# Six of eight 128-row weight blocks in 2 MB tiles of 16 KB packets, the last 256 rows in units of 64

## The chip, the cores and the metric

The kernel runs on one core of a Trainium2 chip. The metric is the device time of one execution in microseconds (us); the engines are TensorE (PE, with its weight loads as PEld), VectorE (DVE), ScalarE (ACT), GpSimd (POOL) and SyncE (SP), which here issues nearly all DMAs.

## The reference

```
dW = einsum('i,ijk->jk', scale * wscale, wq.astype(f32)) + dot(scale, wzp)   # wq: 32 x 1024 x 1024 int32
W  = weight + dW                                                            # 1024 x 1024 f32
b  = bias + einsum('i,ij->j', scale * bscale, bq) + dot(scale, bzp)
out = x + einsum('bsi,oi->bso', x, W) + b                                   # x: 32 x 64 x 1024 f32
```

The 32 integer matrices wq are 134 MB; x and out are 8.4 MB each, weight is 4.2 MB. So 2048 tokens are multiplied by a 1024 x 1024 matrix W that is first summed from 32 scaled matrices. The residual x is had by adding the identity to W.

## The kernel before, in words

**Units.** W is made and used in 16 units of 64 output rows (`UNITS`, `H` = 64). A unit's share of wq comes in eight tiles of 1 MB (`NF` = 8, loop over `t` on L159 and L228). One tile holds the unit's 64 rows of four of the 32 matrices: partition p holds matrix a = p % 4 of the four (`F` = 4) and rows 2c and 2c + 1 with c = p // 4. So each partition receives 8 KB that are contiguous in memory.

**SP** first issues x in four DMAs of 2 MB, each with 16 KB that are contiguous per partition (L157), then tile after tile (L163) into a ring of five slots (`RING` = 5). Tile t waits until DVE has summed tile t - 5 (semaphore `summed`). Once in a unit it also loads the next unit's 64 rows of the f32 weight (256 KB) into every fourth partition of `stage` (L169), and at the end the output (L174, L177).

**POOL** adds ones to the diagonal in `stage` (L199). **DVE** scales and adds each tile into one of two halves of the buffer `W` (`W[:, u % 2, :]`, L244), the first tile of a unit onto `stage`. Unit u + 2 waits for `w_added` of unit u, since it takes the same half.

**PE**, for each unit: `add_w` (L289) sums the four partition groups, with a 0/1 matrix `fold` as weights, into PSUM; ACT takes that to `folded` with the zero point added (L422); `turn_w` transposes it (L298); ACT takes it to `WT` (L428). Then come the products: W's 64 columns are the stationary operand and 512 tokens move, two halves of the array side by side, 32 matmuls for 2048 tokens in two banks (L350). ACT adds the bias (L433), `turn_back` transposes the result (L305), and ACT copies it to `y` (L438). The order on PE is: the products of unit u; `add_w` of unit u + 1, which waits for its sum; then the transposes. In fp32 a matmul of 512 columns shows as two instructions.

**The end.** The last unit is cut finer: `keep_warm` (two matmuls on data of no use, L314, issued when the last but one tile is summed), `add_last` (L323), `turn_last` (L334), four quarters of products (L382), each transposed (L369), copied (L256) and stored (L177).

Of the kernel before, what the change touches and what calls it, by code (L numbers as in the profile page):

```python
# [20 lines left out]
def cond_linear_residual(nc: bass.Bass, x, scale, wq, wscale, bq, bscale, zp, weight, bias, out):  # L21
# [20 lines left out]
    with ctx:  # L42
# [6 lines left out]
        ring = sb("ring", [P, RING, SLOT], I32)  # L49
        xT = sb("xT", [P, KT, TOK])  # L50
        W = sb("W", [P, 2, SLOT])
        stage = sb("stage", [P, SLOT])
        folded = sb("folded", [P, BANK])
        WT = sb("WT", [P, 2, KT, H])
        yT = sb("yT", [P, 2, BANK])
        y = sb("y", [P, TT, OUT])
        ident = sb("ident", [P, P])
        pick = sb("pick", [P, F, G])
        fold = sb("fold", [P, G])
        group = sb("group", [P, F])  # L60
        scale_all = sb("scale_all", [P, N])
        wscale_all = sb("wscale_all", [P, N])
        zp_all = sb("zp_all", [P, N], I32)
        coef = sb("coef", [P, N])
        coef_f = sb("coef_f", [P, NF])
        zp_terms = sb("zp_terms", [P, N])
# [5 lines left out]
        b_col = sb("b_col", [P, UNITS])  # L72
# [5 lines left out]
        tile_loaded = [sem(f"tile_loaded{s}") for s in range(RING)]  # L78
        x_loaded = [sem(f"x_loaded{i}") for i in range(TT // X_TILE)]
        stage_loaded = sem("stage_loaded")  # L80
# [3 lines left out]
        stage_zeroed = sem("stage_zeroed")  # L84
        zeroed = sem("zeroed")
        picked = sem("picked")
        ident_ready = sem("ident_ready")
        resid_added = sem("resid_added")
# [7 lines left out]
        summed = sem("summed")  # L96
        w_added = sem("w_added")
# [4 lines left out]
        WT_ready = sem("WT_ready")  # L102
        bank_done = sem("bank_done")
# [8 lines left out]
        b_rows = W[0:N + 1, 1, 0:OUT]  # L112
        bq_rows = W[0:N, 1, OUT:2 * OUT].bitcast(I32)
# [4 lines left out]
        def y_bank(u, b):  # L118

            return y[:, 2 * b * QT:2 * (b + 1) * QT, u * H:(u + 1) * H].rearrange("p (h t) o -> p t h o", h=2)  # L120

        def bank(u, b):
            return u % 2 * PAIRS + b

        def as_bank(u, b):
            return acc[:, bank(u, b), :].rearrange("p (t h o) -> p t h o", h=2, o=H)


        def last_bank(q):
            return (bank(UNITS - 1, 0) + q) % Q  # L130
# [8 lines left out]
        def last_added(s):  # L139
            return turn[:, (UNITS - 1 + s) % 2, 0:BANK // 2]  # L140

        def last_folded(s):
            return folded[:, s * BANK // 2:(s + 1) * BANK // 2]

        def last_w_turned(s):
            return turn[:, 2 + (UNITS - 1 + s) % 2, 0:BANK // 2].rearrange("k (j r c) -> k j r c", r=2, c=G)

        def last_WT(s):
            return WT[:, (UNITS - 1) % 2, s * KT // 2:(s + 1) * KT // 2, :].rearrange("k j (c r) -> k j r c", r=2)

        def paired_rows(rows):
            return rows.rearrange("(c r) k -> c (r k)", r=2)

        @block.sync
        def _(sp):
            for i in range(TT // X_TILE):
                sp.dma_start(y[:, i * X_TILE:(i + 1) * X_TILE, :], x_rows[:, i * X_TILE:(i + 1) * X_TILE, :]  # L157
                             ).then_inc(x_loaded[i], 16)
            for t in range(UNITS * NF):  # L159
                u, i = t // NF, t % NF  # L160
                if t >= RING:
                    sp.wait_ge(summed, t - RING + 1)
                sp.dma_start(ring[:, t % RING, :],  # L163
                             wq[i:N:NF, u * H:(u + 1) * H, :].rearrange("a (c r) k -> c a (r k)", r=2)
                             ).then_inc(tile_loaded[t % RING], 16)
                if i == RING and u + 1 < UNITS:

                    sp.wait_ge(summed, u * NF + 1)
                    sp.dma_start(stage[0:P:F, :], paired_rows(weight[(u + 1) * H:(u + 2) * H, :])  # L169
                                 ).then_inc(stage_loaded, 16)  # L170


            sp.wait_ge(banks_free, (UNITS - 2) * PAIRS)
            sp.dma_start(out_rows[:, :, 0:(NB - 1) * P], y[:, :, 0:(NB - 1) * P]).then_inc(stored, 16)  # L174
            for q in range(Q):
                sp.wait_ge(banks_free, (UNITS - 1) * PAIRS + q + 1)
                sp.dma_start(out_rows[:, q * QT:(q + 1) * QT, (NB - 1) * P:],  # L177
                             y[:, q * QT:(q + 1) * QT, (NB - 1) * P:]).then_inc(stored, 16)
            sp.wait_ge(stored, 16 * (1 + Q))

        @block.gpsimd
        def _(pool):
            nc.gpsimd.memset(stage[:, :], 0.0).then_inc(stage_zeroed, 1)
            nc.gpsimd.memset(ident[:, :], 0.0).then_inc(zeroed, 1)
            nc.gpsimd.memset(pick[:, :, :], 0.0).then_inc(zeroed, 1)
# [7 lines left out]
            pool.wait_ge(picked, F)  # L193
            for u in range(UNITS):
                pool.wait_ge(stage_loaded, 16 * (u + 1))
                for r in range(2):
                    at = r * IN + u * H + r
                    diag = stage[:, at:at + H - 1:2]
                    nc.gpsimd.tensor_tensor(diag, diag, pick[:, 0, :], ALU.add).then_inc(resid_added, 1)  # L199

        @block.vector
        def _(dve):
            dve.wait_ge(picked, F)
            nc.vector.reduce_sum(fold[:, :], pick[:, :, :].rearrange("p a c -> p c a"), axis=AX.X).then_inc(setup, 1)
            nc.vector.reduce_sum(group[:, :], pick[:, :, :], axis=AX.X).then_inc(setup, 1)
            dve.wait_ge(coefs_loaded, 3 * 16)
            nc.vector.tensor_tensor(coef[:, :], scale_all[:, :], wscale_all[:, :], ALU.mult).then_inc(setup, 1)  # L207
            nc.vector.tensor_tensor(zp_terms[:, :], scale_all[:, :], zp_all[:, :], ALU.mult).then_inc(setup, 1)
# [3 lines left out]
            nc.vector.reduce_sum(zp_sum[:, :], zp_terms[:, :], axis=AX.X).then_inc(setup, 1)  # L212
# [5 lines left out]
            dve.wait_ge(coef_ready, F)  # L218

            def bias_rows():  # L220
# [4 lines left out]
                nc.vector.tensor_scalar(b_rows[0:N, :], bq_rows[:, :], bscale_col[:, 0:1], zp_colf[:, 0:1],  # L225
                                        ALU.mult, ALU.add).then_inc(b_rows_ready, 1)

            for t in range(UNITS * NF):  # L228
                u, i = t // NF, t % NF
                part = W[:, u % 2, :]  # L230
                if i == 0:
                    dve.wait_ge(resid_added, 2 * (u + 1))
                    if u == 1:

                        dve.wait_ge(b_done, 1)
                    if u >= 2:

                        dve.wait_ge(w_added, u - 1)
                if t == RING - 1:
                    bias_rows()  # L240
                dve.wait_ge(tile_loaded[t % RING], 16 * (t // RING + 1))  # L241
                if i:
                    dve.wait_ge(summed, t)  # L243
                nc.vector.scalar_tensor_tensor(  # L244
                    out=part, in0=ring[:, t % RING, :], scalar=coef_f[:, i:i + 1],
                    in1=part if i else stage[:, :], op0=ALU.mult, op1=ALU.add).then_inc(summed, 1)

            dve.wait_ge(w_added, UNITS + 1)
            dve.wait_ge(setup, 6)
            nc.vector.tensor_scalar(last_folded(1), last_added(1), zp_sum[:, 0:1], None, ALU.add).then_inc(half_folded, 1)  # L250
            dve.wait_ge(w_turned, UNITS + 1)
            nc.vector.tensor_copy(last_WT(1), last_w_turned(1)).then_inc(half_ready, 1)

            for q in range(Q):
                dve.wait_ge(y_turned, (UNITS - 1) * PAIRS + q + 1)
# [3 lines left out]
        def _(pe):  # L259
# [12 lines left out]
            for u in range(UNITS):  # L272
# [217 lines left out]
```

## Time and profile before

| what | before |
|---|---|
| median of 3 runs | 383.03 us (382.94 to 383.17) |
| the profiled execution's own time | 382.98 us |
| its span | 380.8 us |
| PE busy | 306.2 us (80%) |
| DVE busy | 306.4 us (80%) |
| ACT busy | 74.8 us (20%) |
| DMA moved | 155.63 MB, 409 GB/s in the mean |
| mean granted clock of TensorE | 0.928 |

The profiled execution's time is its span and 2.2 us around it, and it is within 0.05 us of the median. Busy shares are averages over the whole span and say nothing on which engine is waited for.

### The profile page before, as it was taken

Reading aid. Unit: us, or ns where it says so; the run is one execution under the profiler, and the core shown is the slowest. Engines: PE = TensorE matmul, PEld = TensorE weight load, DVE = VectorE, ACT = ScalarE, POOL = GpSimd, SP = SyncE. Lnnn points to the kernel's source line nnn. Section 1 sums busy time; section 2 is a strip of 40 time slices with the busy share of each in tenths; the row PEclk is TensorE's granted clock in tenths of the full one; section 3 lists DMA queues with packets and bytes.
Section 4 is the critical chain, followed back from the end, with each engine's and each line's share of the span. In section 5 each row is a group of like instructions: output and inputs, shape, how many; then the busy total and the mean of one; then the engine's idle time right before and its main releaser. Section 6 shows DMA issues by size and latency. Waiting matters only on the chain.

```text
span 380.8 us, 3916 instructions
## 1 busy us (share of the span) xinstructions
PE 306.2 (80%) x1612; PEld 126.1 (33%) x1612; DVE 306.4 (80%) x146; ACT 74.8 (20%) x114; POOL 33.1 (9%) x44
## 2 busy tenths in 40 slices
PE   0981349997979798897979797969789696969996
PEld 0870313333324242333333232314232232323363
DVE  0018998998999898989899998989898989989701
ACT  1682010301212121203030211202121203021210
POOL 3000002010020202020202001020202020100000
PEclk9997557998989989898989899999999999999999
DMA  7999999999999999999999999999999999999994
GB/s 253 432 383 422 423 420 422 422 420 420 422 420 421 422 421 422 422 419 424 419 420 421 421 422 421 421 422 419 422 419 422 423 419 422 421 422 422 417 409 134
DMA packets 24595, 155.63 MB, mean 409 GB/s; under 512 B 3041, under 2 KB 5089, under 8 KB 7170
## 3 DMA queue, kind: packets, MB, share of 16 engines
q1 hardware_dynamic: 23904, 154.94, 98.6%
q10 hardware_dynamic: 674, 0.45, 0.4%
q8 instruction: 13, 0.21, 0.2%
q14 instruction: 4, 0.03, 0.0%
HBM read 146.99 MB, written 8.39 MB: 408 GB/s over the span
## 4 chain that ended last, share of the span: by engine, by line
DMA 69%; DVE 23%; PE 5%; issue 1%; SPq 1%; DVEq 0%; ACT 0%; ACTq 0%
DMA ring<-_itok_Bx4096x_dram 69%; DVE W L244 23%; PE acc L382 4%; SPq L163 1%; SPq L157 1%; PE acc L369 0%; PE turn L323 0%; PE acc L305 0%; ACT yT L461 0%; PE turn L334 0%; DVE y L256 0%; DVEq L241 0%; DVEq L243 0%; DVE zp_colf L223 0%; DVE b_coef L222 0%
## 5 line engine op out<-in xcount | busy, mean ns | idle before, releaser
L244 DVE SCALAR_TENSOR_TENSOR W<-ring,coef_f,W 128x2048 f32<-128x2048 int32 x112 | 263.4, 2352 | 23.8 <-DMA ring<-_itok_Bx4096x_dram 13.3
L350 PE MATMUL acc<-xT,WT 128*64 128x512 f32 x960 | 212.0, 600 | 4.6 <-ACT WT L428 4.6
L350 PEld LDWEIGHTS acc<-xT,WT 128*64 128x64 f32 x960 | 68.8, 138 | 138.4 <-issue 131.2
L433 ACT ACTIVATE yT<-acc,b_col 128x512 f32<-128x512 f32 x30 | 20.6, 687 | 189.8 <-PE acc L350 189.8
L199 POOL TENSOR_TENSOR stage<-stage,pick 128x32 f32<-128x32 f32 x32 | 29.9, 954 | 299.8 <-DMA stage<-in_L_cond_weight_dram 299.8
L289 PE MATMUL turn<-W,fold 128*32 128x512 f32 x120 | 23.4, 862 | 40.5 <-DVE W L244 40.5
L244 DVE SCALAR_TENSOR_TENSOR W<-ring,coef_f,stage 128x2048 f32<-128x2048 int32 x16 | 37.6, 2352 | 11.6 <-DMA ring<-_itok_Bx4096x_dram 11.6
L267 PE MATMUL turn<-ident,y 128*128 128x128 f32 x128 | 17.9, 295 | 11.6 <-DMA y<-in_x_dram 10.8
L305 PE MATMUL acc<-ident,yT 128*128 128x128 f32 x120 | 22.7, 321 | 0.0
L305 PEld LDWEIGHTS acc<-ident,yT 128*128 128x128 f32 x120 | 16.3, 165 | 18.5 <-issue 17.6
L422 ACT ACTIVATE folded<-turn,zp_sum 128x512 f32<-128x512 f32 x15 | 10.3, 687 | 54.2 <-PE turn L289 54.2
L289 PEld LDWEIGHTS turn<-W,fold 128*32 128x32 f32 x120 | 2.6, 119 | 52.8 <-DVE W L244 45.7
L267 PEld LDWEIGHTS turn<-ident,y 128*128 128x128 f32 x128 | 15.4, 152 | 13.9 <-issue 9.8
L411 ACT COPY xT<-turn 128x1024 f32<-128x1024 f32 x16 | 15.8, 1013 | 6.8 <-PE turn L267 6.5
L438 ACT COPY y<-acc 128x512 f32<-128x512 f32 x30 | 16.2, 600 | 0.0
L382 PE MATMUL acc<-xT,WT 128*64 128x256 f32 x128 | 14.5, 381 | 0.0
L298 PE MATMUL turn<-ident,folded 128*128 128x128 f32 x60 | 12.6, 348 | 2.2 <-ACT folded L422 2.2
L256 DVE COPY y<-acc 128x256 f32<-128x256 f32 x4 | 1.7, 425 | 14.8 <-PE acc L369 14.8
L275 PE MATMUL acc<-b_coef,W 33*64 33x1 f32 x64 | 3.6, 243 | 11.4 <-DVE W L225 11.4
L207 DVE TENSOR_TENSOR coef<-scale_all,wscale_all 128x32 f32<-128x32 f32 x1 | 0.2, 195 | 15.4 <-DMA zp_all<-in__lenS_dram 15.4
L428 ACT COPY WT<-turn 128x512 f32<-128x512 f32 x15 | 9.4, 627 | 14.3 <-PE turn L298 14.3
L298 PEld LDWEIGHTS turn<-ident,folded 128*128 128x128 f32 x60 | 8.7, 182 | 6.6 <-ACT folded L422 6.0
(35 smaller groups left out, 31.8 us busy)
## 6 DMA issues: line engine op xcount, KB each, us to landing
ring<-_itok_Bx4096x_dram SPq DMA_DIRECT2D x128, 1024.0 KB, 10.6
y<-in_x_dram SPq DMA_DIRECT2D x4, 2048.0 KB, 15.8
out_dram<-y SPq DMA_DIRECT2D x1, 7168.0 KB, 25.4
stage<-in_L_cond_weight_dram SPq DMA_DIRECT2D x15, 256.0 KB, 10.0
out_dram<-y SPq DMA_DIRECT2D x4, 256.0 KB, 3.1
stage<-in_L_cond_weight_dram ACTq DMA_DIRECT2D x1, 256.0 KB, 19.6
W<-in_itok_Bx_dram ACTq DMA_DIRECT2D x1, 128.0 KB
scale_all<-in_condB_scale_dram ACTq DMA_DIRECT2D x1, 16.0 KB, 9.1
```

The lines of the kernel that those rows point to most:

```text
L199: nc.gpsimd.tensor_tensor(diag, diag, pick[:, 0, :], ALU.add).then_inc(resid_added, 1)
L244: nc.vector.scalar_tensor_tensor(out=part, in0=ring[:, t % RING, :], scalar=coef_f[:, i:i + 1], in1=part if i else stage[:, :], op0=ALU.mu ...
L267: mm = nc.tensor.transpose(x_turn(t)[:, k * P:(k + 1) * P], y[:, t, k * P:(k + 1) * P], ident[:, :])
L289: mm = nc.tensor.matmul(turn[j * G:(j + 1) * G, u % 2, :], fold[:, :], rows[:, j // 2, :, :], start=True, stop=True)
L298: mm = nc.tensor.transpose(turn[:, 2 + u % 2, m * P:(m + 1) * P], folded[:, m * P:(m + 1) * P], ident[:, :])
L305: mm = nc.tensor.transpose(acc[:, bank(u, b), t * P:(t + 1) * P], yT[:, b, t * P:(t + 1) * P], ident[:, :])
L350: mm = nc.tensor.matmul(acc[h * H:(h + 1) * H, bank(u, b), :], WT[:, u % 2, k, :], xT[:, k, at:at + BANK], start=(k == 0), stop=(k == KT - 1))
L382: mm = nc.tensor.matmul(acc[h * H:(h + 1) * H, last_bank(q), 0:BANK // 2], WT[:, (UNITS - 1) % 2, k, :], xT[:, k, at:at + BANK // 2], star ...
L411: nc.scalar.copy(xT[:, :, t * P:(t + 1) * P], x_turn(t).rearrange("k (j p) -> k j p", p=P)).then_inc(xT_ready, 1)
L422: nc.scalar.activation(folded[:, :], turn[:, u % 2, :], ACT.Identity, bias=zp_sum[:, 0:1]).then_inc(w_folded, 1)
L433: nc.scalar.activation(yT[:, b, :], acc[:, bank(u, b), :], ACT.Identity, bias=b_col[:, u:u + 1]).then_inc(yT_ready, 1)
L438: nc.scalar.copy(y_bank(u, b), as_bank(u, b)).then_inc(banks_free, 1)
```

## The change

The 1024 rows are split anew: six **blocks** of 128 rows (`BLOCKS` = 6) and then four **units** of 64 rows (`V` = 4).

- A block's tile is 2 MB: the block's 128 rows of four matrices, four rows and so 16 KB to a partition (`R` = 4). Eight tiles to a block, 48 in all (`TILES`). They go through a ring of three slots (`BIG` = 3): tile t waits for the sum of tile t - 3.
- DVE sums a block into the whole of `W` (128 x 4096), so blocks share one buffer; the first tile is a plain scaling (`tensor_scalar`, L309), and waits for `w_added` of the block before. The other seven are on L313.
- A block's 128 rows of weight come as they are into `wgt` (128 partitions, 4 KB each); POOL adds the identity; PE brings them in with eight matmuls (`add_wgt`, L371) into the PSUM banks into which `add_block` (L380, eight matmuls) then adds the sums. SP issues `wgt` behind the third tile of a block, when `wgt_read` says that the one before is read.
- The block's products are 32 matmuls with 128 columns stationary and 512 tokens moving, eight in each of four banks (L467). One buffer `yT` holds one bank's result; the transposes of a bank stand behind the products of the next bank.
- The four units work as before, in 1 MB tiles of 8 KB per partition in five half slots of the same memory (L228, L326), with `stage` in the sixth. The unit's first `turn_back` now stands right behind its products, since `yT` is single. `keep_warm`, `add_last`, `turn_last` and the quarters are kept.
- Several small setup tensors now lie in `W`, `WT` and `folded`. ACT's queue does not wait for a zeroed `stage` any more.

```diff
-            for t in range(UNITS * NF):
-                u, i = t // NF, t % NF
-                if t >= RING:
-                    sp.wait_ge(summed, t - RING + 1)
-                sp.dma_start(ring[:, t % RING, :],
-                             wq[i:N:NF, u * H:(u + 1) * H, :].rearrange("a (c r) k -> c a (r k)", r=2)
-                             ).then_inc(tile_loaded[t % RING], 16)
+            for t in range(TILES):
+                n, i = t // NF, t % NF
+                if t >= BIG:
+                    sp.wait_ge(summed, t - BIG + 1)
+                sp.dma_start(big_tile(t),
+                             wq[i:N:NF, n * P:(n + 1) * P, :].rearrange("a (c r) k -> c a (r k)", r=R)
+                             ).then_inc(tile_loaded[t % BIG], 16)
+                if n and i == BIG - 1:
+                    sp.wait_ge(wgt_read, n)
+                    sp.dma_start(wgt[:, :], weight[n * P:(n + 1) * P, :]).then_inc(wgt_loaded, 16)
...
+                sp.wait_ge(summed, TILES + s - RING + 1 if s >= RING else TILES - BIG + 1 + (s + 1) // 2)
+                sp.dma_start(small_tile(s), wq[i:N:NF, unit_rows(v), :].rearrange("a (c r) k -> c a (r k)", r=2)
+                             ).then_inc(small_loaded[s % RING], 16)
...
+            for t in range(TILES):
+                n, i = t // NF, t % NF
+                if t == BIG - 1:
+                    bias_rows()
+                if i == 0:
+                    if n:
+                        dve.wait_ge(w_added, halves_of(n))
+                    dve.wait_ge(tile_loaded[t % BIG], 16 * (t // BIG + 1))
+                    nc.vector.tensor_scalar(whole_W(), big_tile(t), coef_f[:, 0:1], None, ALU.mult).then_inc(summed, 1)
+                else:
...
+                    nc.vector.scalar_tensor_tensor(out=whole_W(), in0=big_tile(t), scalar=coef_f[:, i:i + 1],
+                                                   in1=whole_W(), op0=ALU.mult, op1=ALU.add).then_inc(summed, 1)
...
+            def add_wgt(n):
+                pe.wait_ge(resid_in_wgt, n + 1)
+                for h in range(2):
+                    if n:
+                        pe.wait_ge(w_folded, halves_of(n - 1) + h + 1)
+                    for j in range(R):
+                        mm = nc.tensor.matmul(turn[j * G:(j + 1) * G, h, :], ident[:, j:P:R],
+                                              wgt[:, h * BANK:(h + 1) * BANK], start=True, stop=False)
+                mm.then_inc(wgt_read, 1)
+
+            def add_block(n):
+                pe.wait_ge(summed, (n + 1) * NF)
+                for h in range(2):
+                    for j in range(R):
+                        at = j * IN + h * BANK
+                        mm = nc.tensor.matmul(turn[j * G:(j + 1) * G, h, :], fold[:, :], whole_W()[:, at:at + BANK],
+                                              start=False, stop=True)
+                    mm.then_inc(w_added, 1)
...
+                        mm = nc.tensor.matmul(acc[:, q, :], block_WT()[:, k, :], xT[:, k, q * BANK:(q + 1) * BANK],
+                                              start=(k == 0), stop=(k == KT - 1))
+                    mm.then_inc(bank_done, 1)
+                    if q:
+                        block_back(n, q - 1)
+                if n + 1 < BLOCKS:
+                    add_wgt(n + 1)
+                    block_back(n, Q - 1)
+                    add_block(n + 1)
+                    turn_block(n + 1)
+                else:
+                    add_w(0)
+                    block_back(n, Q - 1)
+                    turn_w(0)
```

On PE, before, one unit in the middle of the program runs as follows (L289 is `add_w`, L298 `turn_w`, L305 the transposes of the unit before, L350 the products):

```order
L289 MATMUL turn<-W,fold 32x512 x4
L305 MATMUL acc<-ident,yT 128x128 x4
L298 MATMUL turn<-ident,folded 128x128 x4
L305 MATMUL acc<-ident,yT 128x128 x4
L350 MATMUL acc<-xT,WT 64x512 x32
L289 MATMUL turn<-W,fold 32x512 x4
```

After, the same engine runs from the products of the sixth and last block (L467, with the transposes L397 of a bank behind the next bank) into unit 0 and to the sum of unit 1 (L408 is `add_w`, L416 `turn_w`, L491 the unit's products, L423 their transposes):

```order
L467 MATMUL acc<-xT,WT 128x512 x16
L397 MATMUL acc<-ident,yT 128x128 x4
L467 MATMUL acc<-xT,WT 128x512 x8
L397 MATMUL acc<-ident,yT 128x128 x4
L467 MATMUL acc<-xT,WT 128x512 x8
L397 MATMUL acc<-ident,yT 128x128 x4
L408 MATMUL turn<-W,fold 32x512 x4
L397 MATMUL acc<-ident,yT 128x128 x4
L416 MATMUL turn<-ident,folded 128x128 x4
L491 MATMUL acc<-xT,WT 64x512 x32
L423 MATMUL acc<-ident,yT 128x128 x4
L408 MATMUL turn<-W,fold 32x512 x4
```

Where there were 32 half-width matmuls between two sums, there are now 32 full-width ones ahead of the sum of unit 0, and 32 half-width ones ahead of that of each later unit.

The end of the program on PE, after: products of unit 2 (L491), `keep_warm` (L432), `add_last` (L441), `turn_last` (L452) and the first quarters (L522).

```order
L491 MATMUL acc<-xT,WT 64x512 x32
L423 MATMUL acc<-ident,yT 128x128 x4
L432 MATMUL acc<-xT 128x512 x2
L441 MATMUL turn<-W,fold 32x256 x8
L423 MATMUL acc<-ident,yT 128x128 x4
L452 MATMUL turn<-ident,folded 128x128 x4
L522 MATMUL acc<-xT,WT 64x256 x32
```

Before, the row of L423 ahead of `keep_warm` stood between `add_last` and `turn_last`, and the other one behind `turn_last`; everything else here is in the order of before.

## Rows read from the trace of the kernel before

**Rows 1.** The page: span, engines, the span in 40 slices

```profile
span 380.8 us, 3916 instructions
PE 306.2 (80%) x1612; PEld 126.1 (33%) x1612; DVE 306.4 (80%) x146; ACT 74.8 (20%) x114; POOL 33.1 (9%) x44
PEclk9997557998989989898989899999999999999999
DMA  7999999999999999999999999999999999999994
DMA packets 24595, 155.63 MB, mean 409 GB/s; under 512 B 3041, under 2 KB 5089, under 8 KB 7170
```

**Rows 2.** The page: the chain that ended last

```profile
DMA ring<-_itok_Bx4096x_dram 69%; DVE W L244 23%; PE acc L382 4%; SPq L163 1%; SPq L157 1%; PE acc L369 0%; PE turn L323 0%; PE acc L305 0%; ACT yT L461 0%; PE turn L334 0%; DVE y L256 0%; DVEq L241 0%; DVEq L243 0%; DVE zp_colf L223 0%; DVE b_coef L222 0%
```

**Rows 3.** Stretches: start:end, length, busy by engine, clock, DMA share, GB/s

```profile
10.00:20.00 10.00, 9.52 (x65) 8.38 (x65) 0.06 (x1) 6.92 (x7) 0.00 (x0) 1.00 1.02 432
60.00:340.00 280.00, 241.11 (x1155) 86.73 (x1152) 255.09 (x110) 48.85 (x80) 28.98 (x28) 0.95 1.01 421
```

**Rows 4.** Groups by line: DVE's, and PE's full-width matmul (busy us, mean ns)

```profile
L244 DVE SCALAR_TENSOR_TENSOR W<-ring,coef_f,W 128x2048 f32<-128x2048 int32 x112 | 263.4, 2352 | 23.8 <-DMA ring<-_itok_Bx4096x_dram 13.3
L215 DVE SCALAR_TENSOR_TENSOR coef_f<-coef,group,coef_f 128x8 f32<-128x8 f32 x3 | 0.7, 226 | 0.1
L225 DVE TENSOR_SCALAR W<-W,bscale_col,zp_colf 32x1024 f32<-32x1024 int32 x1 | 0.8, 799 | 0.0
L314 PE MATMUL acc<-xT 128*128 128x512 f32 x4 | 2.0, 618 | 0.2 <-DVE W L244 0.2
```

**Rows 5.** Timeline: the end of unit 11's sum on DVE

```profile
272.59 4.85 DVE L244 SCALAR_TENSOR_TENSOR W<-ring,coef_f,W 128x2048 f32<-128x2048 int32 x2 [1.56 <-DMA ring<-_itok_Bx4096x_dram]
277.67 2.35 DVE L244 SCALAR_TENSOR_TENSOR W<-ring,coef_f,stage 128x2048 f32<-128x2048 int32 x1 [0.23 <-DMA ring<-_itok_Bx4096x_dram]
```

**Rows 6.** Timeline: a whole unit of PE and ACT at full clock

```profile
318.49 1.06 PE L289 MATMUL turn<-W,fold 128*32 128x512 f32 x8 [3.28 <-DVE W L244]
319.48 0.66 PE L305 MATMUL acc<-ident,yT 128*128 128x128 f32 x4
319.62 0.69 ACT L422 ACTIVATE folded<-turn,zp_sum 128x512 f32<-128x512 f32 x1 [3.68 <-PE turn L289]
320.36 0.65 PE L298 MATMUL turn<-ident,folded 128*128 128x128 f32 x4 [0.22 <-ACT folded L422]
320.85 0.60 PE L305 MATMUL acc<-ident,yT 128*128 128x128 f32 x4
321.05 0.63 ACT L428 COPY WT<-turn 128x512 f32<-128x512 f32 x1 [0.75 <-PE turn L298]
321.56 1.08 ACT L438 COPY y<-acc 128x512 f32<-128x512 f32 x2
321.73 13.95 PE L350 MATMUL acc<-xT,WT 128*64 128x512 f32 x64 [0.28 <-ACT WT L428]
328.87 0.69 ACT L433 ACTIVATE yT<-acc,b_col 128x512 f32<-128x512 f32 x1 [6.22 <-PE acc L350]
335.73 0.69 ACT L433 ACTIVATE yT<-acc,b_col 128x512 f32<-128x512 f32 x1 [6.18 <-PE acc L350]
338.99 1.07 PE L289 MATMUL turn<-W,fold 128*32 128x512 f32 x8 [3.31 <-DVE W L244]
```

**Rows 7.** Timeline: the start of PE's work on units 0 and 10

```profile
50.72 1.94 PE L289 MATMUL turn<-W,fold 128*32 128x512 f32 x8 [6.19 <-DVE W L244]
255.85 1.93 PE L289 MATMUL turn<-W,fold 128*32 128x512 f32 x8 [3.31 <-DVE W L244]
260.12 13.95 PE L350 MATMUL acc<-xT,WT 128*64 128x512 f32 x64 [0.28 <-ACT WT L428]
```

**Rows 8.** Stretches of PE alone: length, busy, clock, DMA share, GB/s

```profile
252.50:255.80 3.30, 0.04 (x2) 0.96 1.02 425
255.80:259.20 3.40, 3.35 (x16) 0.54 1.02 424
315.20:318.50 3.30, 0.02 (x3) 1.00 1.00 417
318.50:321.70 3.20, 2.73 (x20) 1.00 1.03 428
```

**Rows 9.** The chain in order of time: the last tile

```profile
346.45 9.93 DMA ring<-_itok_Bx4096x_dram
356.40 2.36 DVE W L244
```

**Rows 10.** Timeline: the end

```profile
356.35 1.98 PE L314 MATMUL acc<-xT 128*128 128x512 f32 x4 [0.16 <-DVE W L244]
358.81 1.07 PE L323 MATMUL turn<-W,fold 128*32 128x256 f32 x16 [0.47 <-DVE W L244]
377.48 0.42 DVE L256 COPY y<-acc 128x256 f32<-128x256 f32 x1 [0.28 <-PE acc L369]
```

**Rows 11.** The page: DMA issues, KB each, median us from issue to landing

```profile
ring<-_itok_Bx4096x_dram SPq DMA_DIRECT2D x128, 1024.0 KB, 10.6
y<-in_x_dram SPq DMA_DIRECT2D x4, 2048.0 KB, 15.8
```

More of the change, by code:

```diff
@@ new lines, in cond_linear_residual, with small_tile, unit_WT, y_bank @@
+        stage = ring[:, first_free, 1, :].bitcast(F32)
+        def small_tile(s):
+            place, half = small_places[s % RING]
+            return ring[:, place, half, :]
+        def unit_WT(v):
+            return WT[:, v % 2 * KT * H:(v % 2 + 1) * KT * H].rearrange("k (j o) -> k j o", o=H)
+        def y_bank(v, b):
+            at = COLS + v * H
+            return y[:, 2 * b * QT:2 * (b + 1) * QT, at:at + H].rearrange("p (h t) o -> p t h o", h=2)
+        def bank(v, b):
+            return v % 2 * PAIRS + b
@@ new lines, in load_stage @@
+            def load_stage(v):
+                sp.dma_start(stage[0:P:F, :], weight[unit_rows(v), :].rearrange("(c r) k -> c (r k)", r=2)
+                             ).then_inc(stage_loaded, 16)
+            for s in range(V * NF):
+                v, i = s // NF, s % NF
+                sp.wait_ge(summed, TILES + s - RING + 1 if s >= RING else TILES - BIG + 1 + (s + 1) // 2)
+                sp.dma_start(small_tile(s), wq[i:N:NF, unit_rows(v), :].rearrange("a (c r) k -> c a (r k)", r=2)
+                             ).then_inc(small_loaded[s % RING], 16)
+                if s == 0:
+                    sp.wait_ge(stage_zeroed, 1)
+                    load_stage(0)
+                if i == RING and v + 1 < V:
+                    sp.wait_ge(summed, TILES + v * NF + 1)
+                    load_stage(v + 1)
@@ L271, in _ @@
             pe.wait_ge(b_rows_ready, 2)
[L272 removed]
+            for n in range(BLOCKS):
+                nc.tensor.matmul(acc[:, 0, n:n + 1], b_rows[:, n * P:(n + 1) * P], b_coef[:, :], start=True, stop=True)
+            for v in range(V):
                 for p0 in range(0, P, H):
[L275 to L276 removed]
+                    mm = nc.tensor.matmul(acc[p0:p0 + H, 0, BLOCKS + v:BLOCKS + v + 1], b_rows[:, unit_rows(v)],
+                                          b_coef[:, :], start=True, stop=True)
             mm.then_inc(b_done, 1)
@@ new lines, in add_block, with turn_block @@
+            def add_block(n):
[6 more added lines that the diff above has]
+                    mm.then_inc(w_added, 1)
+            def turn_block(n):
+                for h in range(2):
+                    pe.wait_ge(w_folded, halves_of(n) + h + 1)
+                    if n:
+                        pe.wait_ge(WT_ready, halves_of(n - 1) + h + 1)
+                    for m in range(KT // 2):
+                        mm = nc.tensor.transpose(turn[:, 2 + h, m * P:(m + 1) * P], folded[:, h, m * P:(m + 1) * P],
+                                                 ident[:, :])
+                    mm.then_inc(w_turned, 1)
@@ L287, in add_w, with block_back @@
+            def block_back(n, q):
+                pe.wait_ge(yT_ready, banks_of(n) + q + 1)
+                for t in range(QT):
+                    mm = nc.tensor.transpose(acc[:, q, t * P:(t + 1) * P], yT[:, t * P:(t + 1) * P], ident[:, :])
+                mm.then_inc(y_turned, 1)
+            def add_w(v):
+                pe.wait_ge(summed, TILES + (v + 1) * NF)
+                pe.wait_ge(w_folded, HALVES + v - 1)
                 for j in range(4):
-                    rows = W[:, u % 2, j % 2 * IN:(j % 2 + 1) * IN].rearrange("p (m h k) -> p h m k", h=2, k=P)
@@ new lines, in take_block, with take_block_product @@
+            def take_block(n):
+                for h in range(2):
+                    act.wait_ge(w_turned, halves_of(n) + h + 1)
+                    nc.scalar.copy(
+                        block_WT()[:, h * KT // 2:(h + 1) * KT // 2, :].rearrange("k j (c r) -> k j r c", r=R),
+                        turn[:, 2 + h, :].rearrange("k (j r c) -> k j r c", r=R, c=G)).then_inc(WT_ready, 1)
+            def take_block_product(n, q):
+                act.wait_ge(bank_done, banks_of(n) + q + 1)
+                if n or q:
+                    act.wait_ge(y_turned, banks_of(n) + q)
+                nc.scalar.activation(yT[:, :], acc[:, q, :], ACT.Identity, bias=b_col[:, n:n + 1]).then_inc(yT_ready, 1)
```

350 lines of the change are left out of this document (196 added, 154 removed).

## The prediction

> **What bounds the kernel now.** I read the page first. The DMA row stands at 9 in every slice but the first and the last, and the chain that ended last is 69% DMA of `ring` and 23% DVE's L244, which is a string of tiles that were summed as they landed [rows 1, 2]. DVE and PE are both 80% busy, but neither sets the pace: from 60 to 340 us the DMA share is 1.01 at 421 GB/s [rows 3]. So the stream of wq bounds all but the start and the end. The end is PE's: the last tile lands at 356.4, its sum ends at 358.8 [rows 9], and from there to the end of the span are 22.0 us of `add_last`, quarters of products and stores [rows 10].
>
> PE's slack in the stream is what I looked at next. A unit at full clock [rows 6]: the sum starts at 318.49, the products at 321.73 (3.24 us of PE, ACT, PE, ACT in turn) and take 13.95; then PE waits 3.3 us for the next sum at 338.99. So a unit costs PE 17.2 us of its 20.5.
>
> **The bytes.** The same bytes come. What changes is the packet. There are 17,425 packets of 8 KB or more [rows 1]. 128 tiles with one per partition make 16,384, the 16 loads of `stage` 512, and the four x loads, of 2 MB each [rows 11], account for the rest with 512 of 16 KB. So the trace holds a stretch of 16 KB packets: 10 to 20 us, 432 GB/s, with small setup transfers mixed in, against 421 in the stream of 8 KB ones [rows 3]. That is 2.6%. A 2 MB tile takes 4.98 us at 421 and 4.85 at 432: 0.13 x 48 = **6.3 us** less for the six blocks. The x rows lie otherwise in memory than wq's, so bounds are 0 (the stream's 421 holds) and 6.3. I take 6.3, since the row has the very shape of the new tile: 128 partitions, 16 KB each, 2 MB to a DMA. The last four units stay as they are. The weight's bytes are the same; but before, unit 12's 256 KB had been loaded ahead of the end of unit 11, and that is 0.6 us at 421 GB/s which now falls behind the end of block 5.
>
> One rule of the Trainium skill ("DMA: Bandwidth & Descriptors", section "Why small descriptors are slow (HBM only)") has a fixed cost of about 3 cycles a packet, with one cycle to 32 B. By it a byte in 16 KB packets is 0.6% cheaper (515 cycles against 2 x 259), an estimate of 1.4 us for the six blocks in place of 6.3, which would put the time at 389.9 in place of 385.0, near the second rival. The row of x says more, and I go by the row.
>
> **When the last block is summed.** Before, the last tile of unit 11 is taken up at about 275.0 (the second of the two that start at 272.59, each at 2.43) and had just landed [rows 5]. That tile's bytes are the last of block 5. 275.0 - 6.3 - 0.6 = 268.1. DVE's pass over it: 2.352 us for 2048 elements; the same operation on 8 elements takes 0.226 [rows 4], so 2.13 scale, and 4096 take 2 x 2.13 + 0.23 = 4.5 (bound from above 2 x 2.352 = 4.7). The sum of block 5 ends at **272.6**. The DVE passes (4.5, and between 2.4 and 4.5 for the plain scaling by L225's 0.80 for 1024 [rows 4]) stay under the 4.85 of a tile, so DVE adds nothing.
>
> **What PE has to do from there.** Here is the price. Before, at this point of the stream PE had one unit to multiply; now it has a whole block, and behind it the same units.
> - Block's chain: sum h0, ACT, transpose, ACT as in [rows 6] (3.24), with the sum of the second half (0.85 more on PE) and a second ACT pass between: 3.5. Products begin at 276.1.
> - 32 full-width matmuls. Two of L314 take 1.98 us to the end of the last [rows 4, 10], and a pair of half-width ones in [rows 6] takes (335.73 - 328.87) / 8 = 0.857. A full one costs what a pair costs: 32 x 0.857 = 27.4. Two transposes of banks lie between, 0.5 each (320.36 to 320.85): 1.0. Ends at 304.5.
> - Over to unit 0: transposes of bank 2 (0.5), `add_w` (1.06), ACT's last product and result ahead of `folded` (0.7 + 0.6), 0.69, `turn_w` 0.65, ACT 0.63: by overlap 4.1. Unit 0's products start at 308.6.
> - A unit: 13.75 to the next issue (13.95 to the last end), then transposes 0.5, sum, ACT, transpose, ACT 3.24: 17.5. Its data have long been there: DVE ends the units at about 20 us each from 272.6, so unit 1 at 313 and unit 2 at 333, while PE sums them at 323 and 340. Unit 2's products start at 343.6 and end at 357.4.
> - Then transposes 0.5, and `keep_warm`, which used to fill a wait and now stands in the way: 1.75. `add_last` starts at 359.6.
>
> The last sum would be ready at 356.4 - 6.3 + 2.36 = 352.5. PE comes 7.1 us later. So the end is not set by the stream any more, but by PE behind the last block. The 22.0 us from `add_last` stay, less 0.1 for the transposes that moved ahead: span 381.5.
>
> **The clock.** PE idles longer at a block's end: products 28.4, `add_wgt` two rounds of 0.85, three groups of transposes and the chain make 35.1 of a period of 8 x 4.85 + 1.2 = 40.0 us, an idle stretch of 4.9. Before, after 3.3 us of idleness the clock was 0.54 for 3.4 us in the period at 255.8, and 1.00 in that at 318.5 [rows 8]. At 255.85 it made the chain 4.27 us against 3.24 (260.12 less 255.85) [rows 7]; with two sums in the chain I put 1.3 for the one that counts, that of block 5 (between 0 and 2.5). In the earlier blocks the slack covers it. Span 382.8, and 2.2 around it [the table]: **385.0 us**, 2 us and 0.5% over the profiled execution, which agrees with the median.
>
> **What else could stop the stream.** W is single for blocks, so DVE waits at each block's end for PE's eight sums: 1.9 us, at half clock 3.9 (L289 for four is 1.94 at 50.72) [rows 7]. The ring holds three tiles. A slot's DMA must start before the two tiles behind it have landed, 9.7 us after its own, and DVE has it done after 4.5, or at a block's start after 4.5 + 1.9 - 4.85 + 4.5 = 6.1: over 3 us are left, for an issue and its way. Cold, 2 us less. Costed at nothing; without that cover it is up to 2 us at each of five ends. PE's work for block 0 starts cold at about 72 us and ends at about 111.5, which is when block 1's sum comes; behind PE's `add_wgt` waits SP with the load of `wgt` (`wgt_read`), needed only 30 us later. Block ends then have PE idle again.
>
> **Rivals.**
> 1. *The stream's gain reaches the end.* Then `add_last` starts at 352.5 and the time is 352.5 + 21.9 + 2.2 = 376.6. For it: the DMA row. Against it: PE would have to do in 79.9 us from the end of block 5's sum what I add up to 87.0; this count decides. Chance 0.08.
> 2. *The 16 KB packets bring nothing in wq's pattern.* Block 5 is summed at 278.9, everything behind it comes 6.3 later: 391.3. Half the gain: 388. For it: 421 already holds with a share of 1.01. Against it: 432 in x. Chance 0.15.
> 3. *The ring of three and the single W open holes.* DVE's wait for PE at a block's end eats the margin, above all at half clock, and the DMA row drops there: 2 us at three or more ends, 388 to 394. Against it: 3 us of margin. Chance 0.10.
>
> My forecast has 0.67: PE's backlog with a gain of 4 to 6.3 us, a chain up to 3 us shorter or longer, and the clock's dip or none: 380.5 to 388. About 0.2% is what a measurement of this kernel can tell from no change, here 382.3 to 383.8. Of the 0.67 I put 0.12 below it, 0.13 in it (no dip and a shorter chain) and 0.42 above. So faster 0.20, same 0.13, slower 0.67. The range for 8 in 10 leaves out the first rival, and most of what is past 391: 380.5 to 391.0.
>
> **What would show it.** Right: 430 GB/s or more in the blocks' stretch; `ring`'s last tile landing near 350; PE without idle time from block 5's sum to the end; L432 (`keep_warm`) starting several us after its tile was summed; the chain ending in PE for some 110 us. Wrong: PE waiting for DVE ahead of `add_last` (first rival), GB/s of 421 (second), digits under 9 in the DMA row at block ends, or L309 waiting long for PE (third). It would also be wrong if a full-width fp32 matmul took clearly other than 0.857 us.

## The result, and the profile after

| what | before | after |
|---|---|---|
| median | 382.99 us (382.94 to 383.17, 4 runs) | 388.05 us (387.22 to 389.56, 4 runs) |
| ratio, 95% interval | | 1.0134 (1.0116 to 1.0152) |
| profiled execution, span | 382.98, 380.8 us | 389.56, 387.5 us |

The change costs 5.1 us, 1.3%. The forecast was 385.0, 0.5% slower: the right side and inside the range, but with 2.0 of the 5.1 us. The profiled execution after is the slowest of its four, 1.5 us over the median; the sums below are made against it and say so.

The page after, the lines that answer to [rows 1, 2]:

```profile
span 387.5 us, 3119 instructions
PE 310.5 (80%) x1288; PEld 143.2 (37%) x1288; DVE 283.0 (73%) x98; ACT 79.5 (21%) x114; POOL 28.9 (7%) x26
PEclk9997555699989999899989998999899999999999
DMA  7999999999999999999999999999999999999942
GB/s 262 417 420 419 421 404 430 433 423 433 416 413 419 426 428 429 425 427 426 406 416 431 426 423 423 426 423 420 415 405 381 420 422 422 421 422 415 420 169 82
DMA ring<-_itok_Bx4096x_dram 41%; DVE W L313 21%; PE acc L491 11%; PE acc L467 7%; PE turn L380 5%; PE acc L522 4%; DVE W L309 3%; SPq L207 1%; PE acc L423 1%; PE turn L408 1%; PE turn L416 1%; ACT folded L589 1%; ACT WT L595 0%; PE acc L432 0%; PE acc L397 0%
```

The DMA stream is 41% of the chain where it was 69%, and PE's products of the last block (L467) and of the units (L491) are in it with 18%. DMA is done two slices ahead of the end (4 and 2 tenths). The GB/s row has its deepest dip at 281 to 300 us (405, 381), where the blocks pass over to the units.

PE after, its timeline around the last block's sum, unit 0 and the end (it answers to [rows 6, 10]):

```profile
276.31 3.26 PE L380 MATMUL turn<-W,fold 128*32 128x512 f32 x16 [3.46 <-DVE W L313]
281.73 13.97 PE L467 MATMUL acc<-xT,WT 128*128 128x512 f32 x32 [0.72 <-ACT WT L570]
...
314.02 13.95 PE L491 MATMUL acc<-xT,WT 128*64 128x512 f32 x64 [0.71 <-ACT WT L595]
...
349.45 13.95 PE L491 MATMUL acc<-xT,WT 128*64 128x512 f32 x64 [0.71 <-ACT WT L595]
```

And `keep_warm` and `add_last`, from the same timeline:

```profile
363.83 1.88 PE L432 MATMUL acc<-xT 128*128 128x512 f32 x4
365.64 1.07 PE L441 MATMUL turn<-W,fold 128*32 128x256 f32 x16
```

Behind 276.31 no matmul waits for DVE again. DVE, meanwhile, on the last unit:

```profile
338.28 2.34 DVE L326 SCALAR_TENSOR_TENSOR W<-ring,coef_f 128x2048 f32<-128x2048 int32 x1
340.73 17.09 DVE L326 SCALAR_TENSOR_TENSOR W<-ring,coef_f,W 128x2048 f32<-128x2048 int32 x7
366.78 0.48 DVE L331 TENSOR_SCALAR folded<-turn,zp_sum 128x256 f32<-128x256 f32 x1 [8.96 <-PE turn L441]
```

Block 5's sum ends at 276.25, `add_last` (L441) starts 89.4 us later. The last sum ends at 340.73 + 17.09 = 357.82, and `add_last` starts 7.8 us behind that. Before, it started 0.05 us behind the sum [rows 9, 10].

### The profile page after: what moved, and what is told of

The parts are those of the page before. It is cut to its first block, busy times and chain, and to the rows that moved or that the text cites. A ratio compares the mean times of both kernels' runs of the same rounds, so it can differ in the third digit from the quotient of the medians.

```text
span 387.5 us, 3119 instructions
## 1 busy us (share of the span) xinstructions
PE 310.5 (80%) x1288; PEld 143.2 (37%) x1288; DVE 283.0 (73%) x98; ACT 79.5 (21%) x114; POOL 28.9 (7%) x26
## 4 chain that ended last, share of the span: by engine, by line
DMA 41%; PE 30%; DVE 24%; ACT 2%; SPq 1%; issue 1%; DVEq 0%; ACTq 0%
DMA ring<-_itok_Bx4096x_dram 41%; DVE W L313 21%; PE acc L491 11%; PE acc L467 7%; PE turn L380 5%; PE acc L522 4%; DVE W L309 3%; SPq L207 1%; PE acc L423 1%; PE turn L408 1%; PE turn L416 1%; ACT folded L589 1%; ACT WT L595 0%; PE acc L432 0%; PE acc L397 0%
## 5 line engine op out<-in xcount | busy, mean ns | idle before, releaser
L313 DVE SCALAR_TENSOR_TENSOR W<-ring,coef_f,W 128x4096 f32<-128x4096 int32 x42 | 188.3, 4484 | 21.6 <-DMA ring<-_itok_Bx4096x_dram 20.5
L467 PE MATMUL acc<-xT,WT 128*128 128x512 f32 x384 | 168.2, 593 | 3.1 <-ACT WT L570 3.1
L467 PEld LDWEIGHTS acc<-xT,WT 128*128 128x128 f32 x384 | 71.5, 190 | 87.6 <-issue 87.6
L326 DVE SCALAR_TENSOR_TENSOR W<-ring,coef_f,W 128x2048 f32<-128x2048 int32 x28 | 66.1, 2360 | 2.9
L380 PE MATMUL turn<-W,fold 128*32 128x512 f32 x96 | 20.9, 1022 | 40.9 <-DVE W L313 40.9
L491 PE MATMUL acc<-xT,WT 128*64 128x512 f32 x192 | 41.9, 594 | 2.1 <-ACT WT L595 2.1
L309 DVE TENSOR_SCALAR W<-ring,coef_f 128x4096 f32<-128x4096 int32 x6 | 14.1, 2354 | 32.6 <-PE turn L380 18.3
L262 POOL TENSOR_TENSOR wgt<-wgt,ident 128x128 f32<-128x128 f32 x6 | 19.1, 3189 | 230.0 <-DMA wgt<-in_L_cond_weight_dram 230.0
L491 PEld LDWEIGHTS acc<-xT,WT 128*64 128x64 f32 x192 | 13.5, 137 | 28.6 <-issue 25.7
L380 PEld LDWEIGHTS turn<-W,fold 128*32 128x32 f32 x96 | 3.6, 153 | 51.1 <-DVE W L313 43.8
L397 PEld LDWEIGHTS acc<-ident,yT 128*128 128x128 f32 x96 | 11.5, 141 | 14.4 <-issue 13.5
L397 PE MATMUL acc<-ident,yT 128*128 128x128 f32 x96 | 14.8, 276 | 0.0
L522 PE MATMUL acc<-xT,WT 128*64 128x256 f32 x128 | 14.5, 381 | 0.2 <-ACT WT L636 0.2
L371 PE MATMUL turn<-wgt,ident 128*32 128x512 f32 x96 | 13.4, 681 | 0.0
```

Source lines behind the costliest of these rows:

```text
L262: nc.gpsimd.tensor_tensor(diag, diag, ident[:, :], ALU.add).then_inc(resid_in_wgt, 1)
L309: nc.vector.tensor_scalar(whole_W(), big_tile(t), coef_f[:, 0:1], None, ALU.mult).then_inc(summed, 1)
L313: nc.vector.scalar_tensor_tensor(out=whole_W(), in0=big_tile(t), scalar=coef_f[:, i:i + 1], in1=whole_W(), op0=ALU.mult, op1=ALU.add).then ...
L326: nc.vector.scalar_tensor_tensor(out=part, in0=small_tile(s), scalar=coef_f[:, i:i + 1], in1=part if i else stage[:, :], op0=ALU.mult, op1 ...
L380: mm = nc.tensor.matmul(turn[j * G:(j + 1) * G, h, :], fold[:, :], whole_W()[:, at:at + BANK], start=False, stop=True)
L397: mm = nc.tensor.transpose(acc[:, q, t * P:(t + 1) * P], yT[:, t * P:(t + 1) * P], ident[:, :])
```

## The experiments

The names A, B and C of the theories are those of the expectations: A is PE's backlog behind the last block, B a slow stream of blocks, C a DMA queue with too little in it. Ratios are to the kernel before, on the same chip. The changed kernel was measured three times, at ratios of 1.0134, 1.0127 (base) and 1.0169 (base2), which is 1.6 us from the lowest to the highest. A difference to it that is smaller than this means little unless both ran beside each other.

**v6 and v8: fewer blocks, more units.**

```
-V = 4
+V = 6        # v8: 8
```

> Five blocks and six units in place of six and four. Theory A (the end is set by TensorE, which starts a whole block late and gains back 20.5 - 17.7 us in each unit behind it): the last block is summed one block earlier (235.8), and from there 5.4 + 32.3 + five units of 17.7 + 16.3 put add_last at 360.6 in place of 365.7, so about 5 us less than the changed kernel: 383 us, and TensorE still some 3 us behind the last sum. Theory B (the blocks' stream itself is slow, by holes at the block ends): one sixth of the 5 us between the kernels comes back: 387.2 us.

> Four blocks and eight units. Theory A: TensorE would be ready for add_last at 355.2, before the last sum (some 357), so it waits again, the end is the stream's, and the time is that of the kernel before less what four blocks' 16 KB packets save (32 x 0.07 us by the tile spacing of 4.896 us): 380 to 382 us, faster than before. Theory B: a third of the 5 us comes back: 386.4 us.

v6: 384.03 us, 1.0036 (1.0017 to 1.0054). v8: 384.35 us, 1.0033 (1.0011 to 1.0055). One block fewer takes 4 us off, where A expected 5 and B 0.8: A, not B. In v6's profile `add_last` starts at 359.73 (360.6 expected), 0.95 behind the last sum:

```profile
349.00 9.78 DVE L326 SCALAR_TENSOR_TENSOR W<-ring,coef_f,W 128x2048 f32<-128x2048 int32 x4 [1.27 <-DMA ring<-_itok_Bx4096x_dram]
359.73 1.07 PE L441 MATMUL turn<-W,fold 128*32 128x256 f32 x16
```

But v8 is 2.3 us over its expected upper end. Its PE waits for sums again (`add_last` at 360.80, the last sum at 360.27), so there the stream itself is late: something that the change to V = 6 and 8 does not remove. The v8 profile had 383 GB/s from 194 to 214 us, just behind the change to units (the columns are those of [rows 3]):

```profile
194.00:214.00 20.00, 18.97 (x56) 8.05 (x57) 15.55 (x8) 4.09 (x5) 2.05 (x4) 0.84 1.00 383
```

**nokw, and nokw2 again: `keep_warm` left out.**

```
-                    keep_warm()
                     add_last()
```

> The changed kernel without keep_warm. Theory A: in the changed kernel the two matmuls do not fill a wait but stand between the products of unit 2 and add_last, so 1.7 us less: 386.3 us. If the end were set by the last sum, the time would stay at 388.0 or grow by a cold clock in the tail.

> Once more without keep_warm, beside the changed kernel on the same chip, since the first time the median was that of the changed kernel while its profile had 87.6 us from the last block's sum to add_last in place of 89.5. Theory A (TensorE's backlog): 1.7 to 1.9 us less than the changed kernel. Theory B (the end waits for the last sum or a transfer): the same time.

> The changed kernel again, as the measure for the others of this call: 387 to 389 us, add_last some 8 us behind the last sum.

nokw: 388.03 us, 1.0126 (1.0098 to 1.0153). nokw2: 387.27, 1.0110 (1.0097 to 1.0123), beside base, the changed kernel again, with 388.50, 1.0127 (1.0110 to 1.0144). The profiles have the expected piece: from block 5's sum to `add_last` 87.7 and 87.4 us in these two against 89.4 in after and base. The times don't settle it: 0 to 1.2 us, within a spread of 3 us and more between executions of one kernel.

**p8: the packet halved.** Each tile in two DMAs of 1 MB, with 8 KB per partition. So the DMA is halved with the packet, and what the run shows is the effect of both together.

```
+                for h in range(2):
+                    sp.dma_start(ring[:, t % BIG, h, :],
+                                 wq[...].rearrange("a (c h r) k -> h c a (r k)", h=2, r=2)[h]).then_inc(tile_loaded[t % BIG], 16)
```

> The changed kernel with each 2 MB tile in two DMAs of 1 MB, 8 KB per partition (packets of 8 KB), into the same slot. By the tile spacing (4.896 us in the changed kernel, 2 x 2.483 before) 16 KB packets save 0.07 us a tile: 48 x 0.07 = 3.3 us more, 391.3 us. If they save what the prediction had (0.13): 394.3 us. If they save nothing: 388.0 us.

391.11 us, 1.0209 (1.0189 to 1.0230). By the ratios that is 1.5 to 3.1 us over the changed kernel, after which of its three measurements is taken: 0.03 to 0.065 us a tile. The tiles themselves tell more. DVE takes them up as they land. Its timeline after:

```profile
134.36 4.48 DVE L313 SCALAR_TENSOR_TENSOR W<-ring,coef_f,W 128x4096 f32<-128x4096 int32 x1 [0.41 <-DMA ring<-_itok_Bx4096x_dram]
139.26 4.48 DVE L313 SCALAR_TENSOR_TENSOR W<-ring,coef_f,W 128x4096 f32<-128x4096 int32 x1 [0.42 <-DMA ring<-_itok_Bx4096x_dram]
144.15 4.49 DVE L313 SCALAR_TENSOR_TENSOR W<-ring,coef_f,W 128x4096 f32<-128x4096 int32 x1 [0.40 <-DMA ring<-_itok_Bx4096x_dram]
```

The same stretch of DVE in p8:

```profile
134.84 4.48 DVE L314 SCALAR_TENSOR_TENSOR W<-ring,coef_f,W 128x4096 f32<-128x4096 int32 x1 [0.46 <-DMA ring<-_itok_Bx4096x_dram]
139.82 4.48 DVE L314 SCALAR_TENSOR_TENSOR W<-ring,coef_f,W 128x4096 f32<-128x4096 int32 x1 [0.49 <-DMA ring<-_itok_Bx4096x_dram]
144.79 4.49 DVE L314 SCALAR_TENSOR_TENSOR W<-ring,coef_f,W 128x4096 f32<-128x4096 int32 x1 [0.49 <-DMA ring<-_itok_Bx4096x_dram]
```

The steps are 4.90 us for 2 MB in 16 KB packets (428 GB/s) and 4.97 in 8 KB ones. The stretch from 125 to 155 us says the same; the first line is after, the second p8, which is back at the 421 GB/s of the kernel before:

```profile
125.00:155.00 30.00, 26.44 (x90) 11.74 (x92) 25.64 (x6) 4.76 (x8) 3.52 (x1) 0.98 1.00 427
125.00:155.00 30.00, 26.33 (x87) 11.77 (x89) 25.83 (x6) 4.76 (x8) 3.72 (x1) 0.97 1.01 421
```

The gain is 0.07 to 0.08 us a tile, little more than half of the 0.13 of the prediction. By the fixed cost of about 3 cycles a packet in the Trainium skill ("DMA: Bandwidth & Descriptors", section "Why small descriptors are slow (HBM only)") an estimate would be 0.03 us a tile. The measurement lies between that estimate and the row of x.

**warm: three matmuls of no use in PE's idle time ahead of each `add_block`.**

```
                     block_back(n, Q - 1)
+                    warm_block(n)      # 3 x matmul(acc[:, 0, :], xT[:, k, 0:P], xT[:, k, 0:BANK]) behind banks_free
                     add_block(n + 1)
```

> The changed kernel with three matmuls of no use ahead of each add_block but the first, in TensorE's idle time. Theory A with the clock (after the idle stretch TensorE runs at 1.2 GHz for the sums on which VectorE and the last block's chain wait): the chain from block 5's sum to its products goes from 5.4 to 3.6 us, and VectorE's wait at block ends from 3.6 to about 2.0 us; 386 us or less. If the clock costs nothing here: the same 388 us. If VectorE's wait at the change to the units is what thins the DMA queue there (GB/s of 381 and less), that dip becomes smaller too.

388.24 us, 1.0128 (1.0107 to 1.0148): no change of the time. The last block's chain did get shorter, 3.82 us from its sums to its products (277.45 to 281.27) where the changed kernel has 5.42:

```profile
277.45 1.92 PE L380 MATMUL turn<-W,fold 128*32 128x512 f32 x16 [0.89 <-DVE W L313]
```

The sums take 1.92 us in place of 3.26. The expectation had DVE's waits shortened at every block start; the five fell only from 18.3 to 14.9 us in all. And block 5 was summed at 277.4 in this execution against 276.3 in the other, and the dip at the change to units stayed. By itself this run tells nothing on the time.

**ring3 and ring4: the kernel before with three or four slots.**

```
-RING = 5
+RING = 3        # ring4: 4
```

> The kernel before with three slots of 1 MB in its ring in place of five. It asks whether a thin queue by itself slows the stream: a tile is done 2.4 us after landing, and two tiles of 2.5 us lie behind it, 2.6 us of margin for issue and start, as at the change from blocks to units. Theory C (a thin margin lets single engines run dry when packets are late): slower by some per cent, 386 to 400 us, with GB/s under 420. Otherwise 383 us.

> The kernel before with four slots of 1 MB in place of five, between the five (383) and the three (421 to 469). Three tiles behind a summed one are 7.5 us, 5.1 of margin. Theory C: the loss falls steeply with the margin; 384 to 390 us, with the DMA share near 1.00. If a slot more or less made no difference above three, 383 us.

ring3: 446.96 us in the median, 420.7 to 469.4, so even its fastest execution is 10% over the kernel before. ring4: 387.46 us in the median of three executions, 1.0095 (1.0072 to 1.0119). (A fourth, the profiled one, took 523 us and is left out; from 60 us on PE's clock stood at 0.56 in it and PE was busy without a pause, which is another limit.) Nothing but the number of slots differs from the kernel before, and DVE needs 2.4 us of the 2.5 us that a tile takes to come in all three. In its profiled execution (445.3 us), from 60 to 340 us, ring3 moved 367 GB/s at a DMA share of 0.94, where five slots give 421 at 1.01 [rows 3]:

```profile
60.00:340.00 280.00, 218.02 (x994) 79.27 (x991) 222.74 (x96) 41.71 (x69) 23.72 (x24) 0.88 0.94 367
```

The margin on paper is the tiles behind the summed one, less the summing: 7.6 us with five slots, 5.1 with four, 2.6 with three. So 2.6 us do not keep the stream at its rate, and 5.1 still cost 1%. That is C.

**deep8 and deep4: more slots for the changed kernel.** xT holds 1024 tokens, and the room goes to the ring. All transfers and matmuls stay, but the second half of the tokens is multiplied with what was written last, so half of the output is not the reference's.

```
-BIG = 3
-RING = 5
+BIG = 5
+RING = 6
-        xT = sb("xT", [P, KT, TOK])
+        xT = sb("xT", [P, KT, TOK // 2])      # written at t % 8, read at q % 2
```

> Four blocks and eight units, with room made for more slots: five of 2 MB for blocks, six of 1 MB for units. The room comes from xT, which holds 1024 of the 2048 tokens; all matmuls stay, but the second half of the tokens is multiplied with what was written last, so half of the output is not the reference's. Theory C (the blocks' and the change's queue is thin, which costs the dips): no dip at the change from blocks to units, GB/s of 427 to 429 in the blocks, the last sum at about 356 in place of 360.3, time 379 to 381 us, faster than before. If the dips have another cause: 384 us as with three slots.

> The changed kernel (six blocks, four units) with the same five and six slots and the same halved xT (half of the output is not the reference's). Theory A with C: the stream gets faster, block 5's sum comes 1 to 2 us earlier, and the end stays 111 us behind it: 386 to 387 us; the last sum comes earlier still, at 355 or before, and TensorE is 9 us or more behind it. If the end hung on the stream: 383 us or less.

deep8: 380.71 us, 0.9946 (0.9927 to 0.9965), which is faster than the kernel before, and 3.6 us under v8. The same 20 us behind the change of kind, in deep8:

```profile
194.00:214.00 20.00, 19.59 (x61) 9.00 (x54) 17.55 (x8) 5.25 (x7) 0.81 (x2) 0.91 1.01 421
```

The dip went with the number of slots: 421 GB/s for 383. The DMA share is about 1 in both rows, so what fell in the dip was the bytes moved and not the time in which the DMA engines were busy; why, these runs do not show.

deep4: 387.39 us, 1.0105 (1.0089 to 1.0122), a little over its expected 386 to 387. Its stream had 427 GB/s from 60 to 270 us (424 after), and no dip at the change of kind; the first line is after, the second deep4:

```profile
280.00:300.00 20.00, 19.28 (x53) 9.07 (x52) 19.27 (x9) 4.19 (x6) 1.87 (x2) 1.00 0.98 395
280.00:300.00 20.00, 20.00 (x51) 9.06 (x50) 19.27 (x9) 2.07 (x4) 1.19 (x2) 1.00 1.01 421
```

Block 5 is summed at 274.40, 1.9 us earlier than in the changed kernel's profile, the last sum ends at 355.36, and `add_last` starts at 363.33:

```profile
338.27 17.09 DVE L326 SCALAR_TENSOR_TENSOR W<-ring,coef_f,W 128x2048 f32<-128x2048 int32 x7
364.47 0.48 DVE L331 TENSOR_SCALAR folded<-turn,zp_sum 128x256 f32<-128x256 f32 x1 [9.12 <-PE turn L441]
```

The last sum came 2.5 us sooner than after, and DVE only waited the longer for PE (9.12 in place of 8.96). `add_last` came 2.3 us sooner, near the 1.9 of block 5's sum: a stream without a dip moves the end by about what it moves that sum, which is A.

**deep4all: deep ring, warm chain, no `keep_warm`, together.** The edits of deep4, of warm (ahead of the last block's sum alone) and of nokw.

> Six blocks and four units with five slots of 2 MB and six of 1 MB (xT halved, so half of the output is not the reference's), three matmuls of no use ahead of block 5's sum, and no keep_warm. If the terms read from the profiles are real and add up (1.9 us for the ring up to block 5's sum, 1.6 for the clock on its chain, 1.8 for keep_warm), 5.3 us less than the changed kernel: 383 us. If the end hangs on something else, as the two single runs could be read: 387 us, as with the ring alone.

> The changed kernel on the same chip as the other two: 388 to 389 us.

384.18 us (384.12 to 384.37), 1.0030 (1.0019 to 1.0042), beside base2, the changed kernel, with 389.34, 1.0169 (1.0156 to 1.0182). The difference is 5.2 us, and 5.3 were expected from the three terms read in the profiles. (base2 is the slowest of the three measurements of the changed kernel; by the ratios of the other two the difference is 3.7 to 4.0.) Over deep4, which has the same ring, it is by the ratios 0.75% or 2.9 us, where warm and `keep_warm` were to give 3.4. So the two terms that single runs could not show are there in the sum. How the sum divides is known from the profiles alone. PE, from block 5's sum to `add_last`:

```profile
274.20 1.92 PE L380 MATMUL turn<-W,fold 128*32 128x512 f32 x16 [1.00 <-DVE W L313]
278.01 7.53 PE L472 MATMUL acc<-xT,WT 128*128 128x512 f32 x17 [0.42 <-ACT WT L576]
```

And its `add_last`:

```profile
360.19 1.07 PE L446 MATMUL turn<-W,fold 128*32 128x256 f32 x16
```

And the same two points in base2:

```profile
275.56 3.64 PE L380 MATMUL turn<-W,fold 128*32 128x512 f32 x16 [5.24 <-DVE W L313]
365.42 1.07 PE L441 MATMUL turn<-W,fold 128*32 128x256 f32 x16
```

From block 5's sum (274.14, and 275.50 in base2) to `add_last` these are 86.0 and 89.9 us. So of the 5.2 us between the two executions 1.4 are the earlier sum of block 5 and 3.9 PE's shorter way from there. PE still ends 5.9 us behind a last sum at 354.31.

**v6mix and v8mix: what this points to, with the whole output.** V = 6 or 8, no `keep_warm`, warm ahead of the last block's sum, three slots.

> Five blocks and six units, without keep_warm and with three matmuls of no use ahead of the last block's sum. In the kernel with five and six TensorE was only 1.0 us behind the last sum (add_last at 359.73, last sum 358.78), so 1.0 of the 3.3 us that these two take off TensorE's chain can show, plus what a smaller dip at the change gives: 382 to 383 us, about the kernel before.

> Four blocks and eight units, three slots of 2 MB as in the change, no keep_warm, and three matmuls of no use ahead of the last block's sum. TensorE is then ready before the last sum; VectorE waits 1.3 us less at the change to the units, so the dip there should shrink by about as much as between v6 and v6mix: 382 to 383.5 us, at or just under the kernel before. If the dip stays: 384 us.

v6mix: 382.23 us, 0.9988 (0.9965 to 1.0010). v8mix: 382.98 us, 1.0009 (0.9989 to 1.0028). Both are the kernel before within what can be told, with a wider spread (380.1 to 385.6 and 381.5 to 386.3). The dip stayed in v8mix, where the expectation had it shrink: 383 GB/s from 184 to 194 us and 397 from 194 to 214, though DVE waited 2.10 us for PE there and 3.82 in v8. A shorter wait of DVE is therefore not enough, which leaves the slots. (Its profiled execution, 386.27 us, was its slowest.) No version with the whole output beats the kernel before clearly; deep8 shows what would: the memory for a deeper ring.

## Why the prediction was wrong in size

By its own steps, against the profiled execution (382.8 us of span forecast, 387.5 measured):

- **The bytes.** This step failed. It had 6.3 us for six blocks (0.13 x 48, which is 6.2); the tile steps say 0.07 to 0.08 x 48 = 3.4 to 3.8, and p8's time 1.5 to 3.1. The stretch of x gave 432 GB/s [rows 3], with a share of 1.02; the blocks' steady stretch has 427 with 1.00, and from 60 to 270 us it is 424. The x stretch had small transfers of a second queue beside it and was ten microseconds long; in the kernel after, four stretches of 4 us between 10 and 26 us have 437, 425, 434 and 413, so it was not a steady rate. I had bounds of 0 and 6.3 and took the end of them that the nearest row gave; what was measured lies inside them. The term was too large by at least 2.5 us.
- **Ring and single W**, "costed at nothing" with "over 3 us left": missed too. The third rival had the right place. DVE's wait for PE was 18.3 us over five block starts, 3.7 each (1.9 forecast, 3.9 at half clock). But the wait is not all of it: a margin of this size is by itself too little, as ring3 and ring4 show. Up to block 5's sum the thin ring cost about 2 us: the sum ends at 275.5 to 278.0 in the five profiles of kernels that are the same up to there (after, base, base2, nokw, nokw2), and at 274.1 and 274.4 in deep4all and deep4. Behind it, at the change of kind, the dip is larger, but PE's backlog covers it at V = 4.
- So **block 5's sum** ended at 276.25 in place of 272.6: 3.65 us, the largest part of 4.7. With the deep ring 1.5 to 1.8 of it stayed. That is less than the 2.5 us or more of the packets; a microsecond is within what executions differ by there, and it stays open.
- **The chain to the products**: 3.5 + 1.3 for the clock; measured 5.42 + 0.06, so 0.7 more. The clock's dip came at every block end of the profile after, behind 3.5 to 4.4 us of PE idle time. It stood at 1.00 in the idle stretch ahead of block 5's sums and at 0.57 in the sums. With the clock up, in warm, the same chain took 3.82, so 0.3 is the chain and 1.6 the clock, inside its bounds of 0 and 2.5. The dip is not certain: in p8's profile, 3.54 us of idle time ahead of the last block's sums were followed by sums of 1.93 us. The two stretches after:

```profile
272.80:276.20 3.40, 0.04 (x1) 0.00 (x0) 3.40 (x1) 0.58 (x1) 1.30 (x1) 1.00 1.03 412
276.30:279.70 3.40, 3.39 (x17) 0.80 (x18) 0.03 (x1) 0.78 (x2) 0.35 (x2) 0.57 1.01 417
```

- **32 full-width matmuls at 0.857 us, units at 17.5, `keep_warm` 1.75, the tail 21.9**: right. From the first product to `add_last` 83.5 us were forecast, 83.9 measured (units 17.7), and the tail is 387.5 - 365.6 = 21.9. So the 4.7 us are 3.65 for block 5's sum, 0.7 for the chain and 0.4 here; they all point the same way, and no error hid another.
- **The mechanism**, PE's backlog behind the last block with the end 7 us behind the last sum: right (7.8), and shown by v6, deep4 and deep4all. The opposite rival (the gain reaches the end) needed 79.9 us of PE work; it was 89.4. Rival 2 (no gain from the packets) fell with p8.
- **DVE adds nothing**: right for the blocks. L313 took 4.48 us (4.5 forecast), L309 2.35, the lower end. In the units it was not so: after its wait of 3.42 us for PE, DVE summed 32 tiles without a gap from 279.67 to 357.82, and the last sum came 5.3 us behind the 352.5 forecast. PE's backlog hid that.
- **The signs**: PE without waits for DVE, `keep_warm` late and a chain that runs over PE from block 5's sum on came as named. The 430 GB/s did not (424), the last tile came nearer to 355 than to 350, and one of the third rival's signs was there, L309 waiting for PE; its other one, digits under 9 at block ends, was not.

## What to carry to other kernels

Where a stage waits for a whole piece of work, making the pieces larger moves work of the next engine behind the last of them; count that engine's time from the last piece to the end before you count what the stream saves. Of a ring, count not only whether the next load is issued in time, but how many microseconds of loads are still queued when it is: in the kernel before, 5.1 us in place of 7.6 cost a per cent and 2.6 us ten or more. And take a rate from a stretch that holds nothing but the transfers in question; if there is none, carry both bounds to the end of the sum.

## What the runs showed of the hardware

- A core's DMA stream that needs 2.5 us for a MB lost 1% with four slots of 1 MB and 10 to 22% with three, with the consumer faster than the stream each time. In the dip of v8 the DMA share stayed at 1.00 while the rate fell from 421 to 383 GB/s, and in ring3 the share fell by 7% and the rate by 13%. What delays the packets there is open.
- A tile of 2 MB from the same matrices took 4.90 us in one DMA with 16 KB packets and 4.97 in two with 8 KB ones, 1.5% more (after and p8).
- Scaling 4096 int32 to f32 by `tensor_scalar` took 2.35 us on DVE, against 4.48 for the same elements by `scalar_tensor_tensor` with a second f32 operand.
